# Two of eight cores' batches each: column sums taken earlier, and half of a mask moved from VectorE to GpSimd

### What is the reference?

```python
# x: (16, 64, 256, 256) float32; B, C, T, F; 16 hidden channels, 23 thresholds
def layer(x):
    v = group_norm(x)                                # 32 groups of 2 channels, over T and F
    zt = se_branch(mean(v, axis=2), w1, b1, w2, b2)  # column means: conv, relu, conv, sigmoid
    zf = se_branch(mean(v, axis=3), w1, b1, w2, b2)  # row means
    s = einsum('bctf,oc->botf', zf[:, :, :, None] * zt[:, :, None, :], wf) + bf
    dcomp = where(s > THRESHOLDS[None, :, None, None], s, 0.0)   # 23 thresholds
    gain = einsum('bktf,ck->bctf', dcomp, wf2) + bf2
    return x + gain * v
```

### Which lines change?

GpSimd computes the mask of the second piece of chunks 14 to 30 from the copied values and then multiplies; VectorE compares only the first piece there (a 128x512 instruction in place of 128x1024). The units of batch 1 are redistributed: 4 before the first chunk and none in chunks 0 and 1, then so that at chunk 9 the count done is 26 where it was 24, and 3 units where there were 4 are left for chunk 11; the folds likewise, with one fold ahead of `squeeze(0)`. The scratch of batch 0's time branch moves to another PSUM bank for that. Chunks 1 and 2 are scaled in two instructions rather than one. `spread_s(1)` comes behind the first gain, `compare(1)` behind the first scale, and ScalarE does the last of its sums of squares in a chunk behind `add_mean` and the store.

```diff
@@ -66,17 +66,17 @@
 
 
 
-FIRST_UNITS = 2
-UNITS = [1, 1, 2, 2, 2, 2, 3, 3, 3, 3, 4, 4]
+FIRST_UNITS = 4
+UNITS = [0, 0, 1, 2, 3, 3, 3, 3, 3, 4, 3, 3]
 TURN = len(UNITS) - 1
-FIRST_FOLDS = 1
-FOLDS = [1, 1, 1, 2, 2, 2, 2, 3, 3, 3, 3, 4]
+FIRST_FOLDS = 2
+FOLDS = [0, 0, 1, 2, 3, 3, 3, 3, 3, 3, 3, 2]
 LAST_FOLDS = PIECES * CH - FIRST_FOLDS - sum(FOLDS)
 assert FIRST_UNITS + sum(UNITS) == PIECES * CH and LAST_FOLDS == 4
 
 
 
-JOINED = range(1, TURN)
+JOINED = range(3, TURN)
 
 
 
@@ -85,6 +85,10 @@
 PAIR_BUFS = 2
 
 
+
+OWN_MASK = range(TURN + 3, B * CH - 1)
+
+
 def second_pieces(units):
     return [u // PIECES for u in units if u % PIECES]
 
@@ -95,7 +99,7 @@
 
 
 
-LAGGED = 3
+LAGGED = 2
 
 
 def packed(w1, b1, w2, b2, wf, bf, wf2, bf2):
@@ -181,7 +185,8 @@
         sums = [ps_w[:, 0, 0, 0:F], ps_f[:, 0:F]]
         spread = [ps_w[:, 1, 0, 0:P], ps_f[:, 0:P]]
 
-        over_t, over_f = ps_f[:, F:F + T], ps_h[:, 0:F]
+
+        over_t, over_f = [ps_w[:, 1, 1, 0:T], ps_f[:, F:F + T]], ps_h[:, 0:F]
 
         square = ps_h[:, F:F + NROWS]
         square_1 = ps_h[:, F:F + NROWS // PIECES].rearrange("p (k i e) -> p k i e", k=BLOCKS, i=CH)
@@ -225,6 +230,7 @@
         s_done = sem("s_done")
         copied = sem("copied")
         masked = sem("masked")
+        own_masked = sem("own_masked")
         compared = sem("compared")
         gain_done = sem("gain_done")
         scaled = sem("scaled")
@@ -347,8 +353,14 @@
                 nc.gpsimd.tensor_tensor(rstd[:, b], var[:, b], half_neg, ALU.pow).then_inc(rstd_done, 1)
 
             def compress(g):
+                if g in OWN_MASK:
+                    pool.wait_ge(copied, copies(g, PIECES - 1))
+                    nc.gpsimd.tensor_scalar(maskb[:, g % MASKS, 1], dcomp[:, g % COPIES, 1], thr, None,
+                                            ALU.is_gt).then_inc(own_masked, 1)
                 pool.wait_ge(masked, g)
                 for n in range(PIECES):
+                    if n and g in OWN_MASK:
+                        pool.wait_ge(own_masked, g - OWN_MASK.start + 1)
                     d = dcomp[:, g % COPIES, n]
                     nc.gpsimd.tensor_tensor(d, d, maskb[:, g % MASKS, n], ALU.mult).then_inc(compared, 1)
 
@@ -377,6 +389,9 @@
             pool.wait_ge(par_loaded, 16)
             widen(1)
             widen(2)
+            for c in second_pieces(range(FIRST_UNITS)):
+                if c in PAIRED:
+                    pair_up(c)
             widen(3)
             for g in range(1, B * CH):
                 compress(g)
@@ -415,7 +430,7 @@
 
             def gate(b):
                 act.wait_ge(excited_t, b + 1)
-                nc.scalar.activation(u_of(b), over_t[:, 0:UROWS], ACT.Sigmoid, bias=b2c).then_inc(gates_t_done, 1)
+                nc.scalar.activation(u_of(b), over_t[b][:, 0:UROWS], ACT.Sigmoid, bias=b2c).then_inc(gates_t_done, 1)
                 act.wait_ge(excited, b + 1)
                 nc.scalar.activation(gates[:, b, 0:F], over_f, ACT.Sigmoid, bias=b2c).then_inc(gates_f_done, 1)
 
@@ -458,21 +473,27 @@
             mean_squares(0)
             gate(0)
             copy_s(0)
+            early = second_pieces(range(FIRST_UNITS))
+            squares_of(early[0])
             copy_s(1)
-            for c in second_pieces(range(FIRST_UNITS)):
-                squares_of(c)
             for g in range(B * CH):
                 if g == TURN + 2:
                     gate(1)
                 if g + 2 < B * CH:
                     copy_s(g + 2)
-                for c in second_pieces(units_at(g)):
+
+                mine = early[1:] if g == 2 else []
+                mine = mine + second_pieces(units_at(g))
+                ahead = len(mine) if g == TURN else max(len(mine) - 1, 0)
+                for c in mine[:ahead]:
                     squares_of(c)
                 if g == TURN:
                     mean_squares(1)
                 add_mean(g)
                 if g in FREEING:
                     store(act, g)
+                for c in mine[ahead:]:
+                    squares_of(c)
 
         @block.vector
         def _(dve):
@@ -543,7 +564,7 @@
             def relu(b):
                 dve.wait_ge(squeezed, 2 * b + 1)
                 nc.vector.tensor_scalar(hidden[:, b, F:F + T].rearrange("o (m h) -> o h m", h=HALVES),
-                                        over_t[0:OC].rearrange("o (h m) -> o h m", h=HALVES),
+                                        over_t[b][0:OC].rearrange("o (h m) -> o h m", h=HALVES),
                                         b1c, 0.0, ALU.add, ALU.max).then_inc(hidden_done, 1)
                 dve.wait_ge(squeezed, 2 * b + 2)
                 nc.vector.tensor_scalar(hidden[:, b, 0:F], over_f[0:OC], b1c, 0.0, ALU.add, ALU.max).then_inc(hidden_done, 1)
@@ -576,7 +597,8 @@
                 dve.wait_ge(copied, copies(g, PIECES - 1))
                 if g >= MASKS:
                     dve.wait_ge(compared, PIECES * (g - MASKS + 1))
-                nc.vector.tensor_scalar(maskb[:, g % MASKS], dcomp[:, g % COPIES], thr, None, ALU.is_gt).then_inc(masked, 1)
+                n = slice(0, 1 if g in OWN_MASK else PIECES)
+                nc.vector.tensor_scalar(maskb[:, g % MASKS, n], dcomp[:, g % COPIES, n], thr, None, ALU.is_gt).then_inc(masked, 1)
 
             def scale(g, n):
                 q = PIECES * g + n
@@ -618,12 +640,13 @@
             relu(0)
             out_weights(0)
             weigh(0)
-            units(1)
+            units(2)
             compress_first()
-            units(1)
-            compare(1)
+            units(FIRST_UNITS - 2)
             for g in range(B * CH):
                 scale(g, 0)
+                if g == 0:
+                    compare(1)
                 if g == TURN + 1:
                     moments(1)
                     centre(1)
@@ -663,7 +686,7 @@
             def squeeze(b):
                 pe.wait_ge(zin_done, ZIN * b + 3)
                 for h in range(HALVES):
-                    last = nc.tensor.matmul(over_t[0:OC, h * NROWS:(h + 1) * NROWS], w1s[:, h * OC:(h + 1) * OC],
+                    last = nc.tensor.matmul(over_t[b][0:OC, h * NROWS:(h + 1) * NROWS], w1s[:, h * OC:(h + 1) * OC],
                                             gates[:, b, F:F + NROWS], start=True, stop=True)
                 last.then_inc(squeezed, 1)
                 pe.wait_ge(zin_done, ZIN * (b + 1))
@@ -680,7 +703,7 @@
                 pe.wait_ge(hidden_done, 2 * b + 1)
                 for n in range(PIECES):
                     rows = slice(n * C, (n + 1) * C)
-                    last = nc.tensor.matmul(over_t[rows, 0:UROWS].rearrange("c (i m) -> c i m", i=CH),
+                    last = nc.tensor.matmul(over_t[b][rows, 0:UROWS].rearrange("c (i m) -> c i m", i=CH),
                                             par[0:OC, W2 + n * C:W2 + (n + 1) * C],
                                             hidden[:, b, F:F + T].rearrange("o (i n m) -> o n i m", i=CH, n=PIECES)[:, n],
                                             start=True, stop=True)
@@ -729,19 +752,25 @@
             pe.wait_ge(par_loaded, 16)
             group_sums(0)
             fold(0, units - 1)
+            fold(1, 0)
             squeeze(0)
             spread_rstd(0)
             excite(0)
             spread_s(0)
-            for unit in range(FIRST_FOLDS):
+            for unit in range(1, FIRST_FOLDS):
                 fold(1, unit)
-            spread_s(1)
             pe.wait_ge(wout_done, WOUT)
             folds = FIRST_FOLDS
             for g in range(B * CH):
                 if g == CH:
                     pe.wait_ge(wout_done, 2 * WOUT)
                 gain(g, 0)
+                if g == 0:
+
+                    spread_s(1)
+                    gain(g, 1)
+                    spread_s(2)
+                    continue
                 if g in JOINED or g == TURN + 2:
                     gain(g, 1)
                 if g == TURN + 2:
```

### Where does the old version spend its time?

One profiled execution on the slowest core, in us unless ns is written; L12 is line 12 of the kernel. 1 busy time (PEld: TensorE's weight loads), 2 busy tenths in 40 slices (PEclk: granted clock), 3 DMA queues, 4 the chain that ended last, 5 costly groups with the idle time before them and its releaser, 6 DMA issues.

```text
span 219.4 us, 2964 instructions; the slowest of 8 cores (215.8 to 219.4 us)
## 1 busy us (share of the span) xinstructions
PE 170.4 (78%) x1060; PEld 89.5 (41%) x1060; DVE 180.3 (82%) x236; ACT 125.8 (57%) x142; POOL 100.4 (46%) x113
## 2 busy tenths in 40 slices
PE   0467766563888888999989997869999999999730
PEld 0223333231445444555555554434453553543300
DVE  0449878778757698999999996999999999999960
ACT  2000000000004879988898867667999999999970
POOL 0000000000011578887786836614778778778610
PEclk9999999999587999999999999999999999999996
DMA  6999999999999995999999999945477877877877
GB/s 166 270 331 323 353 326 355 338 347 285 376 323 335 342 353 226 242 376 235 302 366 341 320 314 284 415 200 242 194 308 294 355 312 302 344 305 300 357 314 260
DMA packets 10238, 67.62 MB, mean 308 GB/s; under 512 B 1264, under 2 KB 1264, under 8 KB 2544
## 3 DMA queue, kind: packets, MB, share of 16 engines
q1 hardware_dynamic: 8784, 58.72, 75.7%
q10 hardware_dynamic: 1440, 8.71, 11.6%
HBM read 33.88 MB, written 33.55 MB: 307 GB/s over the span
## 4 chain that ended last, share of the span: by engine, by line
DMA 25%; ACT 21%; PE 20%; DVE 14%; issue 13%; POOL 4%; ACTq 1%; SPq 1%; DVEq 0%; POOLq 0%
DMA ring<-x 25%; ACT ring L440 10%; PE ps_s L703 7%; PE ps_w L716 6%; DVE ring L600 6%; ACT ps_h L404 5%; ACT dcomp L427 5%; DVE bn L491 3%; PE ps_w L651 2%; DVE maskb L579 2%; POOL dcomp L353 2%; DVE bn L503 2%; PE ps_f L651 1%; ACTq L293 1%; POOL small L347 1%
## 5 line engine op out<-in xcount | busy, mean ns | idle before, releaser
L353 POOL TENSOR_TENSOR dcomp<-dcomp,maskb 128x512 f32<-128x512 f32 x62 | 70.7, 1161 | 28.8 <-DVE maskb L579 28.8
L491 DVE BATCH_NORM_STATS2 bn<-ring 128x6 f32<-128x512 f32 x96 | 60.9, 691 | 20.5 <-DMA ring<-x 20.3
L716 PE MATMUL ps_w<-dcomp,wout 64*128 64x512 f32 x256 | 67.7, 614 | 7.5 <-DVE ring L595 3.8
L440 ACT ACTIVATE ring<-ring,small 128x2048 f32<-128x2048 f32 x30 | 60.0, 2000 | 6.3 <-DVE ring L600 5.7
L651 PE MATMUL ps_w<-ring,par 128*64 128x256 f32 x256 | 36.0, 430 | 26.3 <-DMA ring<-x 17.9
L600 DVE SCALAR_TENSOR_TENSOR ring<-ring,small,ps_w 128x1024 f32<-128x1024 f32 x43 | 54.6, 1275 | 2.1 <-PE ps_w L716 1.6
L427 ACT ACTIVATE dcomp<-ps_s,par 128x1024 f32<-128x1024 f32 x31 | 37.1, 1195 | 8.8 <-PE ps_s L703 4.9
L703 PE MATMUL ps_s<-gates,wide 64*128 64x256 f32 x256 | 36.3, 399 | 2.9 <-ACT gates L420 0.7
L716 PEld LDWEIGHTS ps_w<-dcomp,wout 64*128 64x128 f32 x256 | 24.1, 187 | 33.4 <-POOL dcomp L353 18.2
L651 PEld LDWEIGHTS ps_w<-ring,par 128*64 128x64 f32 x256 | 18.9, 153 | 42.2 <-DMA ring<-x 24.7
L703 PEld LDWEIGHTS ps_s<-gates,wide 64*128 64x128 f32 x256 | 25.6, 190 | 23.7 <-issue 19.0
(11 more groups left out here) (53 smaller groups left out, 45.9 us busy)
## 6 DMA issues: line engine op xcount, KB each, us to landing
ring<-x SPq DMA_DIRECT2D x30, 1024.0 KB, 12.8
out<-ring SPq DMA_DIRECT2D x22, 1024.0 KB, 4.0
out<-ring ACTq DMA_DIRECT2D x8, 1024.0 KB, 12.1
ring<-x SPq DMA_DIRECT2D x4, 512.0 KB, 11.9
out<-ring SPq DMA_DIRECT2D x3, 512.0 KB, 5.2
out<-ring SPq DMA_DIRECT2D x2, 256.0 KB, 5.0
par<-packed ACTq DMA_DIRECT2D x1, 283.5 KB, 11.5
par<-packed ACTq DMA_DIRECT2D x1, 32.0 KB, 7.6
```

The lines of the kernel that those rows point to most:

```text
L353: nc.gpsimd.tensor_tensor(d, d, maskb[:, g % MASKS, n], ALU.mult).then_inc(compared, 1)
L440: nc.scalar.activation(chunk(g), chunk(g), ACT.Identity, bias=bias).then_inc(out_ready, 1)
L491: last = nc.vector.bn_stats(bn[:, row:row + 2].rearrange("p r m -> p (r m)"), ring[:, g % RING, n, k].rearrange("p (r f) -> p f r", r=EVEN))
L716: last = nc.tensor.matmul(ps_w[:, n, k], wout[rows, b], dcomp[rows, g % COPIES, n], start=True, stop=True)
```

### How long did it take before?

| what | value |
|---|---|
| time, median of 3 | 221.0 us (220.73 to 221.17) |
| profiled execution | 221.18 us, span 219.4 us on the slowest core (others 215.8 to 218.4) |
| busy, whole span | PE 170.4, DVE 180.3, ACT 125.8, POOL 100.4 us |
| 75 to 100 us | DVE 23.87 of 25, ACT 21.22, POOL 20.90, PE 23.09, DMA share 0.87 |
| 100 to 125 us | DVE 24.13 of 25, ACT 22.44, POOL 19.07, PE 23.15, DMA share 1.00 |
| 140 to 150 us | DVE 9.65 of 10, ACT 6.46, POOL 3.14, PE 7.43, DMA share 0.60 |
| 165 to 180 us | DVE 14.42 of 15, ACT 13.91, POOL 12.41, PE 14.20, DMA share 0.77 |
| ACT per chunk | add_mean (line 440) 2000 ns, copy_s (line 427) 1195 ns |

### Did it help?

New time over old: 1.0726, so slower.

The changed kernel takes 237.43 us (237.15 to 238.16, 6 runs) against 221.22 us for the kernel before, measured beside it: a ratio of 1.0726 with a 95% interval of 1.0687 to 1.0764, 16.2 us slower. The slowest core's span went from 219.4 to 235.3 us.

What follows compares the result with a forecast made beforehand. The prediction took VectorE to bound the kernel from chunk 14 on, then GpSimd after the change. A loss of 1 us on GpSimd, less 1 us at the front and 0.6 us at the turn, gave 220.4 us, range 217.5 to 224.0 us.

Steps and rivals of the forecast that it cites:

- What bounds the kernel: From chunk 14 on, VectorE sets the pace at 3.33 us per chunk; with the mask GpSimd rises to 3.4 to 3.5 us.
- The size of the mask on GpSimd: GpSimd's one-input pass over 512 columns takes 0.65 to 0.8 us, estimated from a 256-column copy of 0.401 us.
- What VectorE saves: From chunk 14 on, half of the mask, about 0.35 us, leaves VectorE, which falls below 3.0 us per chunk.
- The strongest other side: GpSimd's mask takes 1.16 us, so 3.9 us per chunk; 13 chunks lose 7 us, part hidden: about 224.5 us; slower 0.39.
- the main sum: GpSimd, full over some 13 chunks, loses 1 to 2 us, partly absorbed by idle time after the turn: plus 1 us.
- One microsecond earlier at the front: Before the turn, first scale, first store and loads waiting for it come 1 to 2 us earlier; 1 us counted.
- One unit fewer at the turn, 0.6 us: At the turn, where VectorE's last row sums ended at 143.2 us, one unit fewer gains 0.6 us.

### Why was the prediction wrong?

The main cause of the 16.2 us is GpSimd's new mask instruction. It takes 1.56 us (median) for 128x512 values, which brings GpSimd from 2.73 to 4.33 us a chunk, past the 3.29 us that a chunk of the second batch took before, and chunks 16 to 30 then wait for GpSimd. With this mask alone added to the kernel before it took 237.84 us; with the mask alone taken out of the changed kernel it took 220.61 us, against 221.55 us before.

- **What bounds the kernel: right for GpSimd.** The prediction had VectorE setting the pace before, with almost no idle time, and GpSimd becoming the bound once it got the mask. The profile after shows GpSimd busy for 15.00 of 15 us from 165 to 180 us and VectorE for 9.99. That VectorE alone held the pace before is not shown: it was busy for 14.42 of those 15 us, but ScalarE was for 13.91, the chain of work that ended last went over ScalarE and TensorE from one scale to a later one, and no run takes work off VectorE without giving it to GpSimd.
- **The size of the mask on GpSimd: the step that failed.** The prediction estimated 0.65 to 0.8 us from GpSimd's copy of 256 columns in 0.401 us, as if every instruction with one tensor input cost the same per column. A copy of 512 columns did take 0.61 us. The comparison with a threshold took 1.56 us, two and a half times that, and so did a multiplication by a value per partition; the output type made no difference, and a constant instead of the per-partition value only 0.08 us. With 1.56 us in its place, the prediction's own sum gives 2.73 + 1.56 = 4.29 us a chunk and 1.0 us lost per chunk; 4.33 us and 1.04 us were measured. The Trainium skill's page "GPSIMD Engine Reference", in "Engine selection", says that GpSimd's one-input elementwise work runs at roughly line rate, with two inputs about twice as slow as on VectorE. The runs here agree for copies only (0.61 us for 512 columns, 0.8 ns for each column above 256): the comparison, with one tensor input, took longer than GpSimd's two-input multiply of 1.16 us, and the measurement decides. No run here has the same two-input instruction on both engines.
- **What VectorE saves: less than counted.** The prediction took half of the whole mask, 0.35 us, off VectorE, and put it below 3.0 us a chunk. The mask of one piece took 0.56 us where that of both took 0.775 us, so 0.22 us were saved, and two scales of 1.278 us and this mask make 3.11 us. It cost nothing here, as GpSimd was the bound.
- **The strongest other side: the right mechanism, too small in size.** It let the mask cost as much as a multiply, 1.16 us, and came to 224.5 us; the instruction took 0.40 us more than that multiply. Like the main sum, it counted 13 chunks and let GpSimd's idle time after the turn between the batches absorb part of the loss: in the trace nothing was absorbed once GpSimd was full, and 15 chunks paid 1.04 us each.
- **One microsecond earlier at the front: seen in part, and not for the first store.** The change moved the spreading of chunk 1's gates behind the first gain, and by the prediction the first scale, the first store and the loads waiting for stores would come 1 to 2 us earlier for it, 1 us of it to be seen in the time. The first scale started 6.39 us behind the start of the last gates of batch 0, where it was 7.34 us (means of the eight cores). VectorE held it back: on core 1 the gain was done at 71.66 us, but VectorE came to the scale only at 72.77 us, after row sums of batch 1 that the change had moved ahead of it. The first store is released by ScalarE, which copies the spread results of chunks 1 and 2 before it adds the mean to chunk 0; that spreading now came later, and the first store went out 10.98 us behind the gates instead of 10.23. The last load was still issued 1.4 us earlier, at 126.72 us instead of 128.11, but the gates of batch 1 did not come earlier (149.28 us, 148.97 before). The prediction followed the work on TensorE and VectorE and left out the order on ScalarE.
- **One unit fewer at the turn, 0.6 us: not seen.** The prediction let VectorE's last row sums of batch 1 end earlier, with three half-chunk units left for chunk 11 instead of four. They ended at 140.77 us in the mean of the cores, 140.17 us before. The trace of core 1 suggests why: a unit moved ahead of the scale of chunk 11 waited 2.43 us for its load, until 135.25 us, and the 2.44 us of scales came behind it. Before the change the same core had started those scales at 131.69 us. This is a reading of the trace and was not tried by itself. Together the terms of the front and the turn were to give 1.6 us; with the mask taken out, the rest of the change measured a gain of 0.94 us (0.3 to 1.5 us by the interval), and the traces do not show where it arises.

### What carries over to other kernels?

Before an instruction moves to another engine, compare its cost there with the room that engine has in the period. GpSimd had 3.29 - 2.73 = 0.56 us a chunk; even the 0.61 us of a copy did not fit, and a period of 3.34 to 3.45 us was measured with it. Take the cost from the same kind of instruction on the same engine, not from one with as many inputs, and where the profile has none, let the range hold several times the nearest one. When work moves earlier, follow the order on each engine up to the event that matters: here the store waited behind copies, and a sum moved forward put its wait for a load ahead of work that was ready.

### What did the hardware show that was not expected?

On GpSimd, combining 128x512 float32 values with a number took 1.48 us in a comparison with a constant and 1.56 us with a value per partition, in a comparison and a multiplication alike; the comparison grew by about 2.5 ns a column from 256 to 512 columns. Multiplying two tensors of that shape took 1.16 us (1.23 us on average in the changed kernel), and copying one 0.61 us, with or without conversion to bf16. VectorE did the same comparison of 128x512 values in 0.56 us on average.
